# Mamba phase: a new order of TensorE's side work, and the last step of two layer norms on ScalarE as scale and shift

### What does this kernel compute?

```python
def _layernorm(x, axis=-1, eps=1e-05):
    m = jnp.mean(x, axis=axis, keepdims=True)
    v = jnp.var(x, axis=axis, keepdims=True)
    return (x - m) / jnp.sqrt(v + eps)
...
    # Mamba: x is 16 x 256 x 256, D_INNER 512, 16 states, 4 taps
    xr = x @ in_w.T
    xx, res = jnp.split(xr, 2, axis=-1)
    xx = silu(depthwise_causal_conv(xx, conv_w) + conv_b)
    x_dbl = jnp.einsum('bdl,kd->blk', xx, xproj_w)
    delta, B, C = jnp.split(x_dbl, [DT_RANK, DT_RANK + D_STATE], axis=-1)
    delta = jax.nn.softplus(delta @ dt_w.T + dt_b)
    y = _selective_scan(xx, delta, A, B, C, D)      # h = exp(delta A) h + delta B u; y = C h + D u
    return (y * silu(res)) @ out_w.T
...
    # attention, 16 heads of 16
    scores = jnp.where(mask == 0, NEG, q @ k.T / np.sqrt(D_K))
    p_attn = jax.nn.log_softmax(scores, axis=-1)
    return (p_attn @ v) @ Wo.T + bo
...
    x = _layernorm(x + mamba(x))        # layer norm a
    x = _layernorm(x + attention(x))    # layer norm c
    # four more blocks with a layer norm each (other phases)
```

### Which lines change?

TensorE's program: the second input projection (`in_proj(p, 1)`) of slot 3 goes behind the slot's heads, with the first quarter of the convolution right behind it. The convolution is cut from two parts of 16 multiplications in records (8 in the program) into four quarters, one at the end of slot 3, one right behind the heads of slot 4, one at the end of slot 4, one at the end of slot 5; ScalarE reads them in slots 4 and 5 as before. The product with `xproj` moves to the end of slot 9, behind the products for `k`, `v_cols` and `lseT`. The product `neg_v` moves from slot 12 to the end of slot 11.

Layer norms: (y - mean) * rstd on VectorE (`ln_second`, L162) becomes rstd * y + shift on ScalarE, two operations for each norm, behind the exponentials of slots 3 and 4. GpSimd makes shift = -mean * rstd with two operations on 128x2 behind its power.

```diff
@@ -239,6 +239,7 @@
             b_all = sb("b_all", [P, 8, T])
             x1, x1T = sb("x1", [P, TT, D]), sb("x1T", [P, FT, T])
             stats_a, stats_c = stats_of(sb, "A"), stats_of(sb, "C")
+            shift_a, shift_c = sb("shiftA", [P, TT]), sb("shiftC", [P, TT])
 
             ctxT = sb("ctxT", [P, FT, T])
             mask, maskT = sb("mask", [P, TT, T], I32), sb("maskT", [P, TT, T], I32)
@@ -291,17 +292,16 @@
                     i.then_inc(S("in_proj"), 1)
                     k.free = free
 
-                def convolve(b, j):
+                def convolve(b, d):
                     pe.wait_ge(S("diag"), DT * TAPS)
-                    pe.wait_ge(S("in_pad"), 2 * b + j + 1)
+                    pe.wait_ge(S("in_pad"), 2 * b + 2)
                     pe.wait_ge(*ACC.free)
-                    for half in range(2):
-                        d = 2 * j + half
-                        for tap in range(TAPS):
-                            i = nc.tensor.matmul(ACC.t[:, half * T:(half + 1) * T], conv_diag[:, d, tap, :], xx_pad[:, d, tap:tap + T],
-                                                 start=tap == 0, stop=tap == TAPS - 1)
-                    i.then_inc(S("conv"), 1)
-                    ACC.free = S("conv_out"), 4 * b + 2 * j + 2
+                    for tap in range(TAPS):
+                        i = nc.tensor.matmul(ACC.t[:, d % 2 * T:(d % 2 + 1) * T], conv_diag[:, d, tap, :], xx_pad[:, d, tap:tap + T],
+                                             start=tap == 0, stop=tap == TAPS - 1)
+                    if d % 2:
+                        i.then_inc(S("conv"), 1)
+                        ACC.free = S("conv_out"), 4 * b + d + 1
 
                 def head_first(b, h):
                     k = HB[h % 2]
@@ -363,9 +363,6 @@
                                                  start=state == 0, stop=state == NS - 1)
                         i.then_inc(S("summed"), 1)
 
-                    if n == 3 and real(p):
-                        in_proj(p, 1, ACC, (S("in_pad"), 2 * p + 2))
-
 
                     if real(a_):
                         for h in (2 * n, 2 * n + 1):
@@ -384,19 +381,15 @@
 
                     if n == 2 and real(p):
                         in_proj(p, 0, ACC, (S("in_pad"), 2 * p + 1))
+                    if n == 3 and real(p):
+                        in_proj(p, 1, ACC, (S("in_pad"), 2 * p + 2))
+                        convolve(p, 0)
                     if n == 4 and real(p):
                         convolve(p, 1)
                     if n == 15 and real(p):
                         in_proj(p, 2, G, (S("res_in"), 2 * p + 1))
                     if n == 0 and real(it):
                         in_proj(it, 3, G, (S("res_in"), 2 * it + 2))
-                    if n == 9 and real(p):
-                        pe.wait_ge(S("u_silu"), p + 1)
-                        pe.wait_ge(*G.free)
-                        for d in range(DT):
-                            i = nc.tensor.matmul(G.t[0:2 * NS + RANK, 0:T], xproj[:, d, :], u[p % 2][:, d, :], start=d == 0, stop=d == DT - 1)
-                        i.then_inc(S("x_proj"), 1)
-                        G.free = S("bc"), 3 * p + 1
                     if n in (10, 11) and real(p):
                         j = n - 10
                         pe.wait_ge(S("low"), p + 1)
@@ -431,13 +424,15 @@
                             i = nc.tensor.matmul(G.t[:, 0:T], onesb[:, :], keepT[m % 2][:, c, :], start=c == 0, stop=c == TT - 1)
                         i.then_inc(S("kept_sum"), 1)
                         G.free = S("negated"), 3 * m + 1
-                    if n == 3 and real(p):
-                        convolve(p, 0)
                     if n == 4 and real(m):
                         pe.wait_ge(S("ln_a"), 8 * m + 8)
                         pe.wait_ge(*G.free)
                         turn(G, x1).then_inc(S("x1_turned"), 1)
                         G.free = S("x1T"), m + 1
+                    if n == 4 and real(p):
+                        convolve(p, 2)
+                    if n == 5 and real(p):
+                        convolve(p, 3)
                     if n == 5 and real(e):
                         pe.wait_ge(S("ln_c"), 8 * e + 8)
                         pe.wait_ge(*G.free)
@@ -460,16 +455,6 @@
                             i = nc.tensor.matmul(ACC.t[0:H, 0:D], ones16[:, :], V[:, c, :], start=c == 0, stop=c == TT - 1)
                         i.then_inc(S("v_cols"), 1)
                         ACC.free = S("cols"), m + 1
-                    if n == 12 and real(m):
-                        pe.wait_ge(S("negated"), 3 * m + 3)
-                        pe.wait_ge(S("v_added"), m + 1)
-                        pe.wait_ge(*G.free)
-                        for f in range(FT):
-                            for c in range(TT):
-                                i = nc.tensor.matmul(G.t[:, f * T:(f + 1) * T], V[:, c, f * P:(f + 1) * P], negT[:, c, :],
-                                                     start=c == 0, stop=c == TT - 1)
-                        i.then_inc(S("neg_v"), 1)
-                        G.free = S("v_neg"), m + 1
                     if n in (13, 14) and real(p):
                         k = n - 13
                         pe.wait_ge(S("less"), 2)
@@ -494,6 +479,23 @@
                             i = nc.tensor.transpose(k.t[0:H, q * P:(q + 1) * P], nlse[:, q, :], ident[:, :])
                         i.then_inc(S("lse_turned"), 1)
                         k.free = S("lseT"), a_ + 1
+                    if n == 9 and real(p):
+                        pe.wait_ge(S("u_silu"), p + 1)
+                        pe.wait_ge(*G.free)
+                        for d in range(DT):
+                            i = nc.tensor.matmul(G.t[0:2 * NS + RANK, 0:T], xproj[:, d, :], u[p % 2][:, d, :], start=d == 0, stop=d == DT - 1)
+                        i.then_inc(S("x_proj"), 1)
+                        G.free = S("bc"), 3 * p + 1
+                    if n == 11 and real(m):
+                        pe.wait_ge(S("negated"), 3 * m + 3)
+                        pe.wait_ge(S("v_added"), m + 1)
+                        pe.wait_ge(*G.free)
+                        for f in range(FT):
+                            for c in range(TT):
+                                i = nc.tensor.matmul(G.t[:, f * T:(f + 1) * T], V[:, c, f * P:(f + 1) * P], negT[:, c, :],
+                                                     start=c == 0, stop=c == TT - 1)
+                        i.then_inc(S("neg_v"), 1)
+                        G.free = S("v_neg"), m + 1
 
             def vector_program():
                 dve.wait_ge(S("raw_dma"), 16)
@@ -552,15 +554,11 @@
                         dve.wait_ge(S("biased"), m)
                         nc.vector.tensor_tensor(x1[:, :, :], halves(G.t[:, :]), x_in[:, :, :], ALU.add).then_inc(S("ln_a"), 1)
                         ln_first("a", m, stats_a, x1)
-                    if n == 3 and real(m):
-                        ln_second("a", m, stats_a, x1, x1)
                     if n == 3 and real(e):
                         dve.wait_ge(S("o_proj"), e + 1)
                         dve.wait_ge(S("biased"), e + 1)
                         nc.vector.tensor_tensor(x2[e % 2][:, :, :], halves(G.t[:, :]), x2[e % 2][:, :, :], ALU.add).then_inc(S("ln_c"), 1)
                         ln_first("c", e, stats_c, x2[e % 2])
-                    if n == 4 and real(e):
-                        ln_second("c", e, stats_c, x2[e % 2], x2[e % 2])
                     if n == 4 and real(m):
                         dve.wait_ge(S("kept_sum"), m + 1)
                         nc.vector.tensor_scalar(any_kept[:, :], G.t[:, 0:T], 0.0, NEG, ALU.is_gt, ALU.mult).then_inc(S("negated"), 1)
@@ -638,6 +636,18 @@
                         act.wait_ge(S("conv"), 2 * p)
                         act.wait_ge(S("delta"), p)
                         nc.scalar.activation(xx_pad[:, 2 * j:2 * j + 2, TAPS - 1:], halves(ACC.t[:, :]), ACT.Copy).then_inc(S("in_pad"), 1)
+                    if n == 3 and real(m):
+                        act.wait_ge(S("shift_a"), 2 * m + 2)
+                        act.wait_ge(S("ln_a"), 8 * m + 6)
+                        for t in range(TT):
+                            nc.scalar.activation(x1[:, t, :], x1[:, t, :], ACT.Identity, bias=shift_a[:, t:t + 1],
+                                                 scale=stats_a[2][:, t:t + 1]).then_inc(S("ln_a"), 1)
+                    if n == 4 and real(e):
+                        act.wait_ge(S("shift_c"), 2 * e + 2)
+                        act.wait_ge(S("ln_c"), 8 * e + 6)
+                        for t in range(TT):
+                            nc.scalar.activation(x2[e % 2][:, t, :], x2[e % 2][:, t, :], ACT.Identity, bias=shift_c[:, t:t + 1],
+                                                 scale=stats_c[2][:, t:t + 1]).then_inc(S("ln_c"), 1)
                     if n == 8 and real(a_):
                         act.wait_ge(S("exp1"), 16 * a_ + 16)
```

(9 more changed lines are left out.)

### What did one profiled run look like?

The page is one execution under the profiler, slowest core; times in us unless marked ns, Lnnn a source line. Parts: engine busy times, 40 slices in busy tenths (PEclk is TensorE's granted clock), DMA queues, the critical chain, the costliest instruction groups (busy, mean ns, idle before and its releaser), DMA issues.

```text
span 3442.6 us, 51316 instructions
## 1 busy us (share of the span) xinstructions
PE 2765.1 (80%) x17910; PEld 1891.1 (55%) x17910; DVE 2343.3 (68%) x3882; ACT 1838.6 (53%) x4306; POOL 1338.2 (39%) x833
## 2 busy tenths in 40 slices
PE   5788889889888898877679956888888888638980
PEld 3344555555555555544259934566666666527970
DVE  3999999999999999998455554445454545433336
ACT  3567767666676776665246444343444444313435
POOL 2565555555555555554004562112121212250006
PEclk8899999999999999989689968899999999868995
DMA  2033332223333322332224365244444444233224
GB/s 78 31 68 68 67 70 65 45 64 74 62 74 65 71 55 49 70 59 55 41 81 152 120 195 138 67 93 95 100 95 94 100 92 91 69 131 117 77 71 141
DMA packets 303744, 288.37 MB, mean 84 GB/s; under 512 B 78244, under 2 KB 274996, under 8 KB 300420
## 3 DMA queue, kind: packets, MB, share of 16 engines
q1 hardware_dynamic: 290534, 249.68, 30.9%
q0 software_dynamic: 12960, 35.41, 3.5%
HBM read 197.70 MB, written 87.29 MB: 83 GB/s over the span
## 4 chain that ended last, share of the span: by engine, by line
PE 43%; DVE 33%; issue 9%; ACT 7%; DMA 4%; POOL 3%; SPq 1%; DVEq 0%; POOLq 0%; ACTq 0%
DVE hs L514 13%; DVE nmaxC L532 4%; PE bank L362 4%; PE bank L184 3%; DVE probsC L537 2%; DVE hs L525 2%; DVE topX L1944 2%; PE bank L301 2%; PE bank L176 2%; PE bank L2345 2%; PE bank L2347 2%; PE bank L289 2%; PE bank L2346 2%; PE bank L1863 2%; PE bank L1752 1%
## 5 line engine op out<-in xcount | busy, mean ns | idle before, releaser
L760 POOL TENSOR_TENSOR hs<-u,b_all 128x1024 f32<-128x1024 f32 x256 | 607.4, 2373 | 565.7 <-DVE hs L514 349.7
L514 DVE TENSOR_TENSOR_SCAN hs<-dA,hs 128x1024 f32<-128x1024 f32 x256 | 671.1, 2621 | 6.7 <-ACT dA L610 3.8
L362 PE MATMUL bank<-hs,ident 128*128 128x512 f32 x1024 | 539.0, 652 | 2.0 <-DVE hs L525 2.0
L610 ACT ACTIVATE dA<-delta,w_A_log 128x255 f32<-128x255 f32 x1024 | 435.5, 506 | 31.2 <-DVE hs L514 30.4
L632 ACT ACTIVATE bank<-bank,nmaxC 128x256 f32<-128x256 f32 x512 | 227.9, 445 | 218.9 <-DVE nmaxC L532 218.5
L525 DVE TENSOR_TENSOR hs<-hs,bank 128x1024 f32<-128x1024 f32 x256 | 312.6, 1221 | 26.2 <-DVE hs L514 1.4
L362 PEld LDWEIGHTS bank<-hs,ident 128*128 128x128 f32 x1024 | 189.8, 206 | 155.5 <-issue 140.4
L532 DVE TENSOR_REDUCE nmaxC<-bank 128x2 f32<-128x512 f32 x256 | 165.3, 686 | 67.9 <-PE bank L315 67.9
L1944 DVE TENSOR_REDUCE topX<-bank 128x3 f32<-128x384 f32 x256 | 130.1, 552 | 80.9 <-PE bank L1723 80.7
L537 DVE TENSOR_TENSOR probsC<-bank,keepT 128x512 f32<-128x512 f32 x256 | 164.1, 683 | 14.1 <-PE bank L323 13.9
L2554 POOL DMA_INDIRECT w_raw<-sorted_y,y_index x64 | 62.8, 981 | 261.4 <-DMA sorted_y<-y_tile 242.3
(11 more groups left out here) (467 smaller groups left out, 7560.8 us busy)
## 6 DMA issues: line engine op xcount, KB each, us to landing
b_all<-scratch_b SPq DMA_DIRECT2D x64, 512.0 KB, 4.3
sorted_y<-y_tile SPq DMA_DIRECT2D x141, 128.0 KB, 1.7
scratch_q<-q_parts SPq DMA_DIRECT2D x96, 128.0 KB, 2.0
q_packed<-scratch_q SPq DMA_DIRECT2D x96, 128.0 KB, 5.1
scratch_q<-k_parts SPq DMA_DIRECT2D x96, 128.0 KB, 7.3
k_packed<-scratch_q SPq DMA_DIRECT2D x96, 128.0 KB, 5.3
joint<-scratch_q SPq DMA_DIRECT2D x32, 384.0 KB, 4.7
x_tile<-sorted_x SPq DMA_DIRECT2D x71, 128.0 KB, 2.1
```

Source lines behind the costliest of these rows:

```text
L362: i = nc.tensor.matmul(Y[half].t[:, :], ident[:, :], flat(hs[(g - 1) % 3][:, 2 * half:2 * half + 2, :]), start=state == 0, stop=state == N ...
L514: nc.vector.tensor_tensor_scan(flat(h[:, :, :]), flat(dA[g % 2][:, :, :]), flat(h[:, :, :]), 0.0, ALU.mult, ALU.add).then_inc(S("scanned"), 1)
L610: i = nc.scalar.activation(dA[(g + 1) % 2][:, d, 1:], delta[b % 2][:, d, 1:], ACT.Exp, scale=A[:, d, (g + 1) % NS:(g + 1) % NS + 1])
L760: nc.gpsimd.tensor_tensor(hs[(g + 2) % 3][:, :, :], u[b % 2][:, :, :], b_all[:, (g + 2) % 8, :].unsqueeze(1).broadcast_to([P, DT, T]), ALU ...
```

### How long did it take before?

| | before |
|---|---|
| device time, median of 3 runs | 3443.54 us (3425.77 to 3443.88) |
| the profiled execution | 3443.89 us, its span 3442.6 us |
| TensorE busy (PE) | 2765.1 us, 80% |
| VectorE busy (DVE) | 2343.3 us, 68% |
| ScalarE busy (ACT) | 1838.6 us, 53% |
| GpSimd busy (POOL) | 1338.2 us, 39% |
| granted TensorE clock, mean | 0.891 |

### What was predicted before the run?

VectorE was taken to set the pace in the Mamba phase. Norms (31 us) and removed waits (72 us) gave about 103 us at most; less 50 given back, 53 us: 3390 us predicted, range 3350 to 3430.

### What happened to the run time?

The kernel needs nearly the same time, 0.26% less.

| | before | changed |
|---|---|---|
| device time, median of 20 runs each on the same chips | 3441.33 us | 3431.24 us |
| ratio changed / before | | 0.9974, 95% interval 0.9964 to 0.9983 |
| span of the profiled execution | 3442.6 us | 3432.4 us |

The change is a gain of 9 us by the ratio (10 by the medians). The forecast was 53 us, with a range of 3350 to 3430.

The account below looks back on a forecast made before the run.

Parts of the forecast that it names:

- the norms' last step: Last step of both layer norms, moved from VectorE to ScalarE: 1.96 us a batch less on VectorE, some 31 us for 16.
- the 36.7 us before the maxima: VectorE's waits for TensorE before the attention maxima, slots 3 and 4: most should go with projection behind heads, convolution in quarters.
- ScalarE's lateness and all else together: Given back: ScalarE late in slots 3 to 6, TensorE waiting for its copies and short of slack; 3 us a batch.
- the 29.0 us before `v_cols`: VectorE's wait while TensorE waits for u and does part of the xproj product first: nearly all goes with xproj last.
- ScalarE's lateness by the norms: Strongest opposite case: ScalarE's late exponentials and TensorE's waits ending slots 5 and 11 cost 7.5 us a batch; slower 0.06.
- little slack: TensorE, 87% busy already, nearly meets VectorE once VectorE's share is cut by 5 us a batch.

### Why the gain was 9 us and not 53

**What was right: VectorE bounds the phase, and the norms' last step leaves it at a gain.** With the norms' last step on ScalarE alone, and TensorE's order as before, the kernel took 3424.94 us (ratio 0.9955, 0.9937 to 0.9973), a gain of 15 us. The forecast had 31 us for that term before anything is given back. Only 1.15 of 1.96 us a batch arrived, as slots 5 and 6 grew by 1.0 us. Half of that is a wait of 0.52 us for TensorE, which stood behind its convolution without an idle time, and the rest a longer scan. The forecast had put this loss on ScalarE; the trace shows no wait for ScalarE there.

**What was right: an input projection and a convolution in front of the heads hold VectorE.** On top of the norms, moving them behind the heads and cutting the convolution in quarters gave 0.6% (0.9955 to 0.9896; 0.4 of the 1.55 us a batch lie in slots 8 to 13 and go with TensorE's clock there). But the forecast that most of the 36.7 us before the maxima goes was wrong. With the whole change 29.4 us remain. In slots 3 and 4 the wait fell from 2.8 to 0.9 us a batch, and a new one of 1.28 us stands in slot 5. TensorE does two quarters of the convolution and the transposes of x1 in slot 4, waits 0.49 us for ScalarE before the second quarter, and is late with the heads of slot 5 (changed kernel, from the timeline):

```profile
1041.21 2.00 PE L300 MATMUL bank<-xx_pad,conv_diag 128*128 128x256 f32 x8 [0.49 <-ACT work L622]
1045.53 1.29 DVE L534 TENSOR_REDUCE nmaxC<-bank 128x2 f32<-128x512 f32 x2 [1.28 <-PE bank L315]
```

Then ScalarE waits 1.68 us for the last quarter, which TensorE does at the end of slot 5:

```profile
1045.93 1.75 PE bank L300 x8
...
1048.08 0.47 ACT work L622
1048.54 1.82 ACT bank L630 x8
1050.37 0.49 ACT x2T L662
1050.86 1.59 ACT dA L608 x4
...
1052.47 2.31 DVE hs L516
```

This is the changed kernel's chain of work that ended last (start us, us, what) in slots 5 and 6. It goes from the quarter over ScalarE's exponentials to the decay and the scan. Slots 5 and 6 grew by 2.1 us a batch together. The forecast put 3 us a batch for ScalarE's lateness and all else together; slots 2 to 7 alone used that up. The norms' 28.4 us and the 36.7 us of waits, over 14.5 batches, are 4.5 us that should have left them; 1.5 did.

**The step that failed, and the main cause: that the 29.0 us before `v_cols` (32 us for 16 batches) could be had by putting the product with xproj last.** The wait went, but the move cost 27 us in place of a gain. Behind the transposes for `lseT` the product starts late and at a low clock, and slot 10 waits for it. With only this product put back in its old place and all the rest of the change kept, the kernel took 3403.96 us (ratio to the kernel before 0.9888, 0.9863 to 0.9912), 27 us less than the whole change with 3431.24. So the rest of the change is worth 1.1%, and this one move took three quarters of that away. (3403.96 and 3431.24 are from two chips, on which the kernel before took 3440.92 and 3441.33 us.) What happened, by the trace:

- In the old order TensorE waited 2.7 us a batch for u, and then all of slot 9's side work ran. In the new order it did the short product for `v_cols` early and then stood 3.2 us a batch (44.6 us in 14 batches) at the transposes for `lseT`, whose bank VectorE frees only with its product of that slot. The product with xproj began 4.9 us after the slot's scan, not 2.6.
- After that idle time TensorE's granted clock fell to 0.54 and 0.61 of full speed (first two lines, changed kernel), near its lower level of 1.2 GHz, and the product ran in it: 599 ns for a multiplication on average, against 403 ns with the product in its old place, where TensorE was idle 2.35 us and the clock stayed at 1.00 (last line, the kernel with only this product put back):

```profile
core 0: us, PE busy (x), PEclk, DMA share, GB/s
1067.00:1069.00 2.00, 1.25 (x4) 0.54 0.00 0
1069.00:1071.00 2.00, 2.00 (x7) 0.61 0.00 0
1151.00:1153.00 2.00, 2.00 (x10) 1.00 0.00 0
```

- All of it landed at the border of slot 10. The heads of slot 10 came 4.3 us after its scan began, where 1.3 was usual, so VectorE waited 1.1 us for them (with a like wait in slot 12, 19.2 us in the phase, none before). The scan of slot 10 also waited 1.0 us for ScalarE's decay: once `v_cols` no longer held VectorE, ScalarE's SiLUs and the two table loads around them were the next to hold it.
- GpSimd's multiplication for the next scan waits for TensorE's sums. Late by 1.9 us in slot 10, it still ran when the scan of slot 11 began, which took 3.18 us and not 2.28; with the product put back it took 2.81. The scan of slot 13 took 2.73 us, with the product put back 2.43, and 2.28 before. So VectorE was as busy as before with less work: a scan took 2571 ns on average before, 2622 with the product put back, 2664 with the whole change. Only the second half of that growth belongs to this move.

The low clock isn't new: in the kernel before, the same product took 2.8 to 3.6 us in each of the 12 batches in the middle of the phase, at 0.52 to 0.65. There `v_cols` was what paid. With the product in its old place `v_cols` waits at most 0.70 us where the clock is 1.00, and 1.7 to 2.3 us where it is low: the product and the short one for `v_cols` behind it then take 2.85 + 1.70 us in place of 1.93 + 1.04. So most of the 29.0 us came with the low clock, and not with the order. In the late place it is slot 10 that pays. In a kernel with the late product, but projection and convolution as before, slots 9 to 13 took 31.1 us in the three batches in which the product took 2.6 to 2.7 us, and 32.2 to 32.5 in the eight in which it took 3.65. That the move cost 27 us is shown; how much of it is the order by itself and how much the clock that fell with it isn't, as no run holds the clock still.

neg_v, moved to the end of slot 11, waits there 1.8 us for ScalarE's last copy, and was the other suspect. By itself it costs nothing that shows: with it in either place, and xproj in its old one, the kernel took 3403.96 and 3402.21 us. Behind the late product it isn't free. In the whole change slots 12 and 13 took 13.8 us in the 6 of 12 batches in which neg_v ran at full clock (1.97 us), and 15.5 us in the 6 in which it took 2.4 to 3.6 us. No run has the late product with neg_v put back, so its part isn't measured.

ScalarE's lateness by the norms, the rival, isn't the main cause either: the two kernels with 3402 and 3404 us have the norms on ScalarE. That TensorE would have "little slack" was in the forecast, but as a share, 87% busy. The share hardly moved (1266.34 to 1257.09 us). What counted was where in the batch TensorE became late.

The reading that would have helped: the 2.85 us of the product in the kernel before are its time at a granted clock of 0.65; at 1.00 the same eight multiplications take 1.93 us. With the product in its old place and the rest of the change the wait before `v_cols` was 13.4 us, not 29.0, as the clock stayed at 1.00 in 9 of 12 batches. Why it stayed there, no run shows.

### What carries over to other kernels?

When work is moved behind another piece in an in-order queue, look at what that piece waits for, and not only at what the moved work waited for: here a wait for u that was worth 2.7 us was exchanged for a wait of 3.2 us for a bank, with the large product behind it, at the border of a slot. Each move in a pipelined schedule is best tried on its own: the three moves and the norms, together 10 us by the medians, contained 37 us of gain and a single loss of 27. A wait of 29 us in total is the most that its removal can give, and it gives that only if the next engine in line is early too; here ScalarE's decay then held the next scan for 1.0 us a batch. And the time of a product on TensorE is read together with its granted clock there, since a move can change both.

### What did the runs show of the hardware?

A scan on VectorE (two inputs in SBUF) and an elementwise multiplication on GpSimd with two inputs in SBUF don't run side by side here. If GpSimd began first, the scan took its 2.28 us plus nearly the whole time that GpSimd still had: 4.24 us behind a multiplication with 2.09 us to go, and 2.97 us when an addition ahead of that multiplication was moved away, so that it had 0.82 us to go. If the scan began first, GpSimd's subtraction for k took 2.68 us and not 1.16. The Trainium skill, "SBUF — State Buffer", section "Who interferes with whom", states that a VectorE instruction with two SBUF inputs contends with a GpSimd instruction that reads SBUF, as over an exclusive lock, and that the order of issue decides which of the two blocks; the trace agrees, with these numbers for the scan. I had not expected that a late TensorE would show up as a longer scan on VectorE: the busy time of an engine can hold another engine's lateness.

TensorE's clock differed for the same eight multiplications with xproj. With only this product put back they took 1.93 us at a granted clock of 1.00 in 9 of the 12 batches in the middle of the phase, after an idle time of 2.35 us, and 2.6 us at 0.72 to 0.73 in the other 3, after the same idle time. In the kernel before, after 2.65 us, they took 2.8 to 3.6 us in all 12; with the norms' step on ScalarE alone, again after 2.4 to 2.65 us, 1.93 us in 2 batches and 2.3 to 3.3 us in 10. So the length of the idle time alone doesn't tell which it will be. In the changed kernel, with 3.2 us of idleness and the short transposes before them, they took 3.0 to 3.65 us. With xproj back, neg_v ran near the lower clock in every batch of the middle (609 ns for a multiplication on average, 459 in the changed kernel, 391 in its old place), and that cost no time that shows.
